# Routing of a mixture of experts placed inside the attention loop, one and two batches behind it

**Profile.** How to read it: one execution, slowest core, us unless ns; L and a number is a source line. 1 busy time by engine, 2 the same in 40 slices (tenths; PEclk the granted TensorE clock), 3 DMA queues, 4 the chain that set the end, 5 groups by cost and what they waited for, 6 DMA issues and landing times. The chain is left out here.

```text
span 1416.3 us, 24450 instructions
## 1 busy us (share of the span) xinstructions
PE 1116.8 (79%) x5291; PEld 642.4 (45%) x5292; DVE 824.6 (58%) x1920; ACT 628.9 (44%) x1512; POOL 772.7 (55%) x770
## 2 busy tenths in 40 slices
PE   5599579999999999974867677339999999999400
PEld 1355112333333333323534344228888878888300
DVE  4465489888888888405765554214444444444297
ACT  1345027676776776762443343014444444444200
POOL 0010026666666666761777777725555555555386
PEclk9799569999999999995786776769999999999755
DMA  6878969549449455014455544948544454454297
GB/s 143 171 258 301 162 88 107 91 64 121 70 69 132 63 75 92 2 60 146 167 200 190 183 176 178 273 113 286 153 149 147 149 154 146 150 150 138 104 419 308
DMA packets 126685, 217.61 MB, mean 154 GB/s; under 512 B 19929, under 2 KB 95280, under 8 KB 125508
## 3 DMA queue, kind: packets, MB, share of 16 engines
q1 hardware_dynamic: 100716, 160.48, 47.6%
q0 software_dynamic: 19968, 50.77, 9.9%
q10 hardware_dynamic: 5952, 5.79, 1.3%
HBM read 128.31 MB, written 92.84 MB: 156 GB/s over the span
## 5 line engine op out<-in xcount | busy, mean ns | idle before, releaser
L723 POOL TENSOR_TENSOR at_pr<-at_pr,near 128x436 f32<-128x436 f32 (+1 forms) x256 | 285.1, 1118 | 182.3 <-ACT at_pr L664 178.7
L594 DVE TENSOR_REDUCE at_nm<-at_s 128x1 f32<-128x512 f32 x512 | 321.0, 683 | 58.9 <-PE at_s L741 55.9
L664 ACT ACTIVATE at_pr<-at_st 128x512 f32<-128x512 f32 x512 | 271.8, 598 | 113.6 <-PE at_st L755 113.0
L1416 POOL DMA_INDIRECT y<-ex_y,ex_x x224 | 220.5, 984 | 182.1 <-issue 111.5
L1495 PE MATMUL ex_up<-weights,ex_xT 128*128 x896 | 235.0, 385 | 5.2 <-issue 5.2
L1029 POOL DMA_INDIRECT slots<-rt_rows,rt_slots x192 | 187.9, 978 | 75.5 <-issue 73.7
L741 PE MATMUL at_s<-ks,qs 96*128 96x512 bf16 x512 | 204.5, 405 | 30.5 <-PEq L229 16.4
L755 PE MATMUL at_st<-qs,ks 111*128 111x512 bf16 x512 | 192.0, 385 | 6.4 <-ACT at_pr L664 6.3
L1495 PEld LDWEIGHTS ex_up<-weights,ex_xT 128*128 128x128 f32 x896 | 167.6, 191 | 40.8 <-issue 19.6
L1459 DVE TENSOR_TENSOR ex_h<-ex_sg,ex_up 128x128 f32<-128x128 f32 x224 | 64.4, 288 | 205.7 <-ACT ex_sg L1437 203.0
L1437 ACT ACTIVATE ex_sg<-ex_up 128x128 f32<-128x128 f32 x224 | 62.2, 278 | 210.8 <-PE ex_up L1495 210.8
(11 more groups left out here) (159 smaller groups left out, 1280.8 us busy)
## 6 DMA issues: line engine op xcount, KB each, us to landing
ex_x<-slots SPq DMA_DIRECT2D x224, 130.0 KB, 2.1
yy<-y SPq DMA_DIRECT2D x8, 2304.0 KB, 23.3
parts<-pr_parts SPq DMA_DIRECT2D x8, 1536.0 KB, 5.7
qs<-parts SPq DMA_DIRECT2D x96, 128.0 KB, 7.2
ks<-parts SPq DMA_DIRECT2D x96, 128.0 KB, 7.8
weights<-in_experts SPq DMA_DIRECT2D x8, 1536.0 KB, 8.3
acc<-x SPq DMA_DIRECT2D x16, 512.0 KB, 4.2
yy<-y SPq DMA_DIRECT2D x8, 768.0 KB, 25.1
```

What stands on the lines that cost most here:

```text
L594: v.reduce_max(nm[:, j:j + 1], sp_[j % 3][:, :], X, negate=True).then_inc(c["mx"].sem, 1)
L664: s.activation(pr[k % 4][:, j, :], st_[m % 3][:, :], ACT.Exp).then_inc(c["ex"].sem, 1)
L723: g_.tensor_tensor(pr[k % 4][:, :, lo:hi], pr[k % 4][:, :, lo:hi], near[:, h:h + 2, at:at + hi - lo], ALU.mult).then_inc(c["mul"].sem, 1)
L1416: g.indirect_dma_start(sc["y"], bass.IndirectOffsetOnAxis(ap=x[u][:, E + 1:E + 2].bitcast(U32), axis=0), y[u % YR][:, :], None, bounds_che ...
```

**Old kernel.**

- time, median of 3 runs (lowest to highest): 1417.58 us (1414.69 to 1420.22)
- profiled execution: span: 1416.3 us
- TensorE matmul busy: 1116.8 us (79%)
- VectorE busy: 824.6 us (58%)
- GpSimd busy: 772.7 us (55%)
- ScalarE busy: 628.9 us (44%)
- instructions: 24450

**Computes.**

```python
x = x + attention(layernorm(x), ctx)          # 16 heads of 16, relative position bias, softmax, Wo
h = layernorm(x)
scores = sigmoid(h @ gate.T)                  # tokens x 32
sfc = scores + e_score_correction_bias
_, gidx = top_k(sfc.reshape(T, 8, 4).max(-1), 4)
_, topk_idx = top_k(where(group mask of gidx, sfc, 0), 6)
tw = 2.5 * scores[topk_idx] / sum(scores[topk_idx])
routed = sum over chosen e: tw_e * (silu(h @ gate_e.T) * (h @ up_e.T)) @ down_e.T
shared = (silu(h @ sg.T) * (h @ su.T)) @ sd.T
x = x + routed + shared
```

**Patch.** Routing's work is dealt out over the chunks of the attention loop: the norm, the gate's logits and the choice of a batch one batch later, counts and scatters two batches later, the shared expert in both. Two more rounds of the loop follow the eight, for routing alone. All routing products share one PSUM bank (z); scores keep two banks, transposed scores three. x1 stays in SBUF (two buffers) and is not written to DRAM. A scattered row is no longer copied six times with its own weight and place: each token has one row of 256 values and 32 pairs (weight, place), and the experts stage picks its expert's pair by a register. silu becomes a tanh form. The results' rows in DRAM are ordered by partition. Expert weights take the memory of the bias, query and key stacks, and are loaded when those are done. The loops are unrolled.

```diff
-ROWW = E + 4
+ROWW = E + 2 * NE
+RT_STATS, RT_RSTD, RT_XN, RT_XT, RT_LG, RT_CHOOSE, RT_COUNT, RT_SCATTER = 12, 13, 14, (15, 16), 18, 20, 0, 8
+def shared_at(n, k):
+    for b in (n - 1, n - 2):
+        if 0 <= b < B:
+            begins = {(B + 1, 2 + 6 * t): t for t in range(TB)} if b == B - 1 else \
+                {(b + 1, 20): 0, (b + 1, 26): 1, (b + 2, 2): 2, (b + 2, 8): 3}
+            if (n, k) in begins:
+                return b, begins[n, k]
+    return None
...
-        sp_ = [ps(f"s{i}", [P, S]) for i in range(3)]
+        sp_ = [ps(f"s{i}", [P, S]) for i in range(2)]
         st_ = [ps(f"st{i}", [P, S]) for i in range(3)]
+        z = ps("z", [P, S])
+        def batches(n):
+            return (n - 1 if 1 <= n <= B else None), (n - 2 if n >= 2 else None)
...
-                v.reduce_max(nm[:, j:j + 1], sp_[j % 3][:, :], X, negate=True).then_inc(c["mx"].sem, 1)
+                v.reduce_max(nm[:, j:j + 1], sp_[j % 2][:, :], X, negate=True).then_inc(c["mx"].sem, 1)
+                        if k == RT_STATS:
+                            stats(b1)
+                        if k == RT_XN:
+                            normalise(b1)
+                        if RT_CHOOSE <= k < RT_CHOOSE + 10:
+                            choosing(b1, 2 if k < RT_CHOOSE + 9 else 1)
+                    if b2 is not None and k in (RT_COUNT + 1, RT_COUNT + 2, RT_COUNT + 3):
+                        choosing(b2, 2 if k < RT_COUNT + 3 else 4)
+                    up, down = shared_at(n, k - 1), shared_at(n, k - 5)
+                    if up:
+                        gate_hidden(*up)
+                    if down:
+                        add_shared(*down)
...
+                s.activation(sg[:, :], z_up[:, 0, :], ACT.Tanh, scale=0.5).then_inc(r["silu"].sem, 1)
...
+            for n in range(B + 2):
+                b1, b2 = batches(n)
+                for k in range(CH):
+                    if n < B:
+                        near_bias(n, k)
+                    if b1 is not None and k == RT_RSTD:
+                        norm(b1)
+                    if b2 is not None and k >= RT_SCATTER:
+                        scatter(b2, k - RT_SCATTER)
...
-                if j == 0 or j >= 3:
-                    t.wait_ge(c["mx"].sem, c["mx"].value(n, max(j - 2, 0)))
+                t.wait_ge(c["mx"].sem, c["mx"].value(n, j - 1))
+                        if k in RT_XT:
+                            rows_back(b1, RT_XT.index(k))
+                        if k == RT_LG:
+                            logits(b1)
+                    if b2 is not None and k == RT_COUNT:
+                        count(b2)
+                    back, down = shared_at(n, k - 2), shared_at(n, k - 4)
+                    if back:
+                        hidden_back(*back)
+                    if down:
+                        shared_down(*down)
...
+            def choice(n, u, at, used):
+                column = entry(v, 2, n, 2 * (NE - 1))
+                v.wait_ge(step("x_in", u).sem, at("x_in", u))
+                v.tensor_copy(wi[u][:, :], x[u][:, bass.ds(column + E, 2)]).then_inc(step("wi", u).sem, 1)
...
-        y_rows = sc["y"].rearrange("(n t p j) e -> n p t (j e)", t=TB, j=TOPK, p=P)
+        y_rows = sc["y"].rearrange("(n p t j) e -> n p t (j e)", t=TB, j=TOPK, p=P)
```

More of the change, by code:

```diff
@@ L498, in near_range, with route_counts, attend @@
     return max(lo, 0), min(hi, S), max(lo, 0) - lo
-def attend(nc, a, sc, c, passed, ident, identb, near, qs, ks, acc, acc_in):
+def route_counts(count, sem):
+    return dict(
+        once=sem("rt_once"), init=sem("rt_init"), end=sem("rt_end"), pads=sem("rt_pads"), padrow=sem("rt_padrow"),
+        tab=sem("rt_tab"), tiles=sem("rt_tiles"), dummy=sem("rt_dummy"), base_out=count("rt_base_out", 16),
+        scat=[count(f"rt_scat{u}", 16 * TB * TOPK, 0) for u in range(2)],
+        stats=count("rt_stats", 8), rstd=count("rt_rstd", 2), xn=count("rt_xn", TB), tp=count("rt_tp", 2),
+        xT=count("rt_xT", 2), lg=count("rt_lg"), ex=count("rt_ex"), r=count("rt_r", R_STEPS),
+        cnt=count("rt_cnt"), up=count("rt_up", TB), silu=count("rt_silu", TB), h=count("rt_h", 2 * TB),
+        ht=count("rt_ht", TB), hT=count("rt_hT", TB), dn=count("rt_dn", TB), base=count("rt_base", TB),
+    )
+R_SELECTED = 22
+R_CHOSEN = 29
+R_COUNTED = 31
+R_STEPS = 37
+T_LAST = 16
+def attend(nc, a, sc, c, r, passed, ident, identb, near, qs, ks, tiles, weights, weights_in):
     with ExitStack() as es:
@@ L504, in sb, with rt, pair @@
             return es.enter_context(nc.sbuf_tensor("at_" + name, shape, dt))
+        def rt(name, shape, dt=F32):
+            return es.enter_context(nc.sbuf_tensor("rt_" + name, shape, dt))
+        def pair(name, shape, dt=F32):
+            return [rt(f"{name}{u}", shape, dt) for u in range(2)]
         def ps(name, shape, dt=F32):
@@ L526, in _, with pad @@
+        def pad(eng, experts):
+            with eng.Fori(experts.start // 4, experts.stop // 4) as e4:
+                for e in range(4):
+                    at = eng.value_load(padidx[0:1, bass.ds(e4 * 4 + e, 1)], min_val=0, max_val=PADS - P)
+                    eng.dma_start(sc["slots"][bass.ds(at, P), :], padrow[:, :]).then_inc(r["pads"], 16)
         @block.sync
         def _(sp):
-            def stacks(n, odd, half):
-                load_stacks(sp, sc, qs, ks, c["stack"], n, odd, half)
@@ L546, in residual @@
             def residual(n):
[L547 to L551, removed]
+                sp.wait_ge(r["base_out"].sem, r["base_out"].value(n - 2))
+                sp.dma_start(x1[n % 2][:, :, :], x_rows[n]).then_inc(c["res"].sem, 16)
+            sp.dma_start(wo[:, :, :], a["wo"].rearrange("(c p) e -> p c e", p=P)).then_inc(c["once"], 16)
@@ new lines, in _ @@
+            values_in(0)
+            load_stacks(sp, sc, qs, ks, c["stack"], 0, 0, 1)
+            maxima(0, 0)
+            load_stacks(sp, sc, qs, ks, c["stack"], 1, 1, 0)
+            for dst_, src in ((gate, a["gateT"].rearrange("(c p) e -> p c e", p=P)), (wsh, a["shared"]), (wsd, a["shared_dn"]),
+                              (ebias, a["ebias"].to_broadcast([P, NE])), (earlier, a["earlier"].rearrange("p (i j) -> p i j", j=NG)),
+                              (regions, a["regions"]), (before32, a["before"])):
+                sp.dma_start(dst_[tuple(slice(None) for _ in dst_.shape)], src).then_inc(r["once"], 16)
@@ L552, in batch @@
+            for n in range(B):
+                if n + 1 < B:
                     sp.wait_ge(c["v"].sem, c["v"].value(n))
                     values_in(n + 1)
-                maxima(n, odd, 1)
-                if not last:
+                maxima(n, 1)
+                if n + 1 < B:
                     sp.wait_ge(c["st"].sem, c["st"].value(n - 1))
-                    stacks(n + 1, 1 - odd, 1)
-                if not first:
-                    store(n - 1)
+                    load_stacks(sp, sc, qs, ks, c["stack"], n + 1, (n + 1) % 2, 1)
+                if n >= 2:
+                    store_base(n - 2)
@@ L561, in batch @@
                 residual(n)
[L562 to L567, removed]
-            sp.dma_start(wo[:, :, :], a["wo"].rearrange("(c p) e -> p c e", p=P)).then_inc(c["once"], 16)
-            values_in(0)
[L571 to L586, removed]
+                if n + 2 < B:
+                    sp.wait_ge(c["st"].sem, c["st"].value(n, CH))
+                    load_stacks(sp, sc, qs, ks, c["stack"], n + 2, n % 2, 0)
@@ new lines, in _ @@
+                if n + 1 < B:
+                    maxima(n + 1, 0)
+            sp.wait_ge(c["st"].sem, c["st"].value(B - 1))
+            sp.wait_ge(c["mul"].sem, c["mul"].value(B - 1))
+            for i in range(B):
+                part = slice(i * (NE // B * WE), (i + 1) * (NE // B * WE))
+                sp.dma_start(weights[:, part], a["experts"][:, part]).then_inc(weights_in, 16)
+            store_base(B - 2)
+            sp.wait_ge(r["padrow"], 1)
+            sp.dma_start(sc["slots"][PADS:PADS + P, :], padrow[:, :]).then_inc(r["dummy"], 16)
@@ L588, in _ @@
+            sp.wait_ge(r["end"], 1)
+            pad(sp, range(NE // 2, NE))
+            store_base(B - 1)
+            sp.wait_ge(r["base_out"].sem, r["base_out"].value(B - 1))
+            sp.wait_ge(r["tiles"], 16)
+            sp.wait_ge(r["dummy"], 16)
+            sp.wait_ge(r["pads"], 16 * NE)
         @block.vector
@@ L623, in add_residual @@
                     v.wait_ge(c["res"].sem, c["res"].value(n))
[L624 to L628, removed]
+                half_ = x1[n % 2][:, 2 * i:2 * i + 2, :]
+                v.tensor_add(half_, mp[:, :, :].rearrange("p a b -> p (a b)").rearrange("p (t e) -> p t e", e=E), half_).then_inc(c["x1"].sem, 1)
@@ new lines, in stats @@
+            def stats(b):
+                v.wait_ge(c["x1"].sem, c["x1"].value(b))
+                v.wait_ge(r["rstd"].sem, r["rstd"].value(b - 1))
+                for t in range(TB):
```

(184 more changed lines are left out.)

660 lines of the change are left out of this document (221 added, 439 removed).

**Estimate beforehand.** TensorE was taken to bound attention and GpSimd's scatters routing; overlapped, batches 55, 70, 420 and 74, scatters two times 33 and tables 12 made 697 us, ending at 897 instead of 933: 36 us less, likeliest 1381 us, range 1340 to 1430.

**Outcome.** The edit cost 1.6% of the run time.

The kernel after the change takes 1442.43 us (median of 4 runs, 1436.54 to 1445.26) beside 1418.9 us for the kernel before in the same comparison: the ratio is 1.0158, with a 95% interval of 1.0125 to 1.0191, so the change makes the kernel slower by 1.6%. The forecast was 1381 us.

What follows compares the result with a forecast made beforehand.

Steps and rivals of the forecast that it cites:

- batch 7, no scores: Attention loop after batch 6: batch 7, without scores, was put at 74 us.
- The end of the routing: Behind the loop: two times 33 us for the last scatters on GpSimd, and 12 us for tables.
- Batch 0: First batch of the attention loop, counted from 200 us on: put at 55 us.
- The full batch: Loop batches carrying routing: three engines at 63 to 72 us, taken as 84 us each, five making 420 us.
- TensorE's work: In a full batch of the loop: TensorE's 53 us grow by some 19 us through routing.
- The mis-sized term: VectorE in a full batch: its 46 us grow by some 17 us, fewer operations as the hit table goes.
- The strongest way to the other side: Loop: in-order queues lock step through two banks; full batch 95 us, 75 us added, about 1455 us; slower given 0.16.
- Batch 1: Second batch of the attention loop: put at 70 us.
- a start of the experts at 933 us: Experts' start, behind routing: about 933 us before the change, 897 us after, 36 us less.

**Why the prediction was wrong.**

The forecast was 1381 us, 36 us faster; measured were 1442 us, 1.6% slower. In the profiled executions the stretch from the loop's begin to the experts' first product was forecast at 697 us and took 768.3 us (199.6 to 967.9 us), where the kernel before took 748.3 us. The sum was off most at the two ends of the loop: the stretch behind it came out 36.8 us longer than forecast and batch 0, which has no routing, 17.5 us longer; the five full batches together came out 19.7 us longer. The sum's terms, one by one:

| term | forecast, us | measured, us |
|---|---|---|
| batch 0, no routing in it | 55 | 72.5 |
| batch 1 | 70 | 73.8 |
| batches 2 to 6, full ones | 420 | 439.7 |
| batch 7, no scores | 74 | 67.5 |
| end: scatters of two batches, tables | 78 | 114.8 |

**The main cause.** The change had some 202 us to win, as the stretch behind the loop shrank from 316.8 to 114.8 us, and paid 222 us for it in a loop that grew from 431.5 to 653.5 us, since TensorE was already busy 53 of every 55 us there. Of the 222 us, 151.5 are TensorE's own busy time (414.1 to 565.6 us, at a mean granted clock of 0.91 instead of 1.00) and 70.5 are time in which it stands still (17.4 to 87.9 us). The forecast had the loop at 619 us and the stretch behind it at 78 us. Two places outside the full batches, which it had not counted, were enough for the loss. With ScalarE's last 16 pads (transfers that write padding rows into the experts' slots) dealt over the last round the time fell from 1.6% to 0.26% above the kernel before, 18.7 us; with the third score bank given back to the scores it fell by 12.8 us; with both the kernel took 1415.44 us and was 0.3% faster than before. They aren't all that is missing to the 36 us of the forecast: GpSimd's scatters cost a full batch 10 us (told below), an estimated 50 us in five, which is also more than the whole loss.

**The end of the routing** was the term with the largest error, 37 us, and the step that failed first. It counted GpSimd's scatters (two times 33 us) and 12 us of tables, and no chain beside them. In the last round the shared expert of the last batch goes tile by tile through one bank (z, shared by all routing products), and ScalarE issued 16 pads and wrote the tile table, 27 us in all, ahead of the first tile's copy; the experts began at 968 us, 34 us behind the last scatter's start. With the pads dealt out they began at 948 us. The trace shows another 12.9 us in which GpSimd stood still between scatters (866 to 879 us), since the norm of the last batch comes ahead of the other scatters in its order; that was not tried.

**Batch 0** was put at 55 us. The forecast tied the two score banks to VectorE's delays in batches with routing, and batch 0 has none. In the kernel before, with two score banks and no other edit, batch 0 went from 57.7 to 71.9 us, and with three banks in the kernel after it went from 72.5 to 61.1 us. Most of it is clock: with two banks the granted clock came to stay at its upper level some 20 us later, and the same 283 products kept TensorE busy 64.8 us instead of 54.4 us. The forecast had no term for that.

**The full batch** was forecast at 84 us and took 88.8 us, as a mean of five 87.9. TensorE's work was right: 72 us were forecast, 76.5 us measured at a clock of 0.90, and 71.3 us with the scatters left out, at 0.98. The mis-sized term is VectorE's: 63 us forecast, 72.1 us measured. Its small operations between GpSimd's were taken at the times they have in the routing stage of before. In the loop a batch's four normalisations took 4.51 us where they took 1.48 us in the last round, and the scale of the gate's exponentials took 1.53 us where it took 0.23 us. Moved to ScalarE, the normalisations gave back 3.5 us a batch and 14.8 us in all; with the scatters left out a batch took 78.9 us, TensorE being busy 5.2 us less and standing still 4.7 us less. So GpSimd's scatters cost the loop 10 us a full batch, though GpSimd itself is idle 27 of 88.8 us. That 84 us were as near as this owes something to luck: they were taken above the fullest engine's 72 us without a sum for the waits.

**The strongest way to the other side**, which the forecast gave as in-order queues that lock step through the two score banks, with 95 us a batch, was half right. The queues do lock step: TensorE waited 12.3 us a full batch, 4.7 us for the shared expert's rows, 4.3 us for the maxima, 3.0 us for the normalised rows. But the score banks are not the link: with three of them a full batch stayed at 88.8 us, and TensorE waited 15.5 us for VectorE, 10.8 of them at routing products in the bank z, which stand between the scores in its program order. Whether a second bank for these would shorten the batch wasn't tried.

**Batch 1** was 4 us off, and batch 7 came out 6.5 us shorter than forecast. The forecast's gain was besides counted from a start of the experts at 933 us, where the kernel before starts them at 944.6 us; the larger room did not change the side.

**What to carry to other kernels.**

Work that is moved into a loop costs its full time on an engine that is already busy there; what it can win is the idle time of the others, so the first sum is the fullest engine's busy time with the new work in it, and the second each engine's small operations at the durations that they have beside the loop's other work. Where the loop is left, write down every engine's program order by hand: a transfer that is issued ahead of a copy, or a norm ahead of scatters, is cheap in a full loop and stands in the open in the last round. A buffer taken from one stream can be missed most where the loop starts (14 us in batch 0 here, 2.8 us in a middle batch of the kernel without routing), so the steady state alone doesn't price it.

**What the runs showed of the hardware.**

Some of VectorE's short operations took three to eight times as long when one of GpSimd's bias multiplies ran or came up meanwhile, and then ended just behind it. The scale of the logits' exponentials (line 751 of after) over all eight batches, min/median/max:

```profile
L751 DVE TENSOR_SCALAR rt_sig<-rt_ex x8: 226/1525/1530, 316.4 to 889.5; 128x128 f32<-128x128 f32 x8
```

The same line of the kernel without scatters in the loop:

```profile
L749 DVE TENSOR_SCALAR rt_sig<-rt_ex x8: 226/1210/1210, 317.1 to 830.5; 128x128 f32<-128x128 f32 x8
```

With multiplies alone it takes 1.21 us, with multiplies and scatters 1.53 us, and 0.23 us in the last round, where no multiply is left. All seven long scales of after end 0.1 us behind the end of a multiply. Scatters alone do not do it: in the last round four normalisations ran beside one scatter (880.47 to 881.69 us) in 0.41 to 0.50 us each, where one in a full batch took 2.02 us from 557.47 us, during a scatter, to 559.48 us, behind the multiply that ended at 559.32 us. Row maxima (0.68 us) and reciprocals (0.95 us) kept their times. The Trainium skill, page SBUF — State Buffer, section "SBUF: two separate sides", says that VectorE and GpSimd share a pair of ports that one of them holds for a whole instruction, against VectorE's operations in a mode with two ports or with two inputs from SBUF; the cast that ended at 522.01 us, just behind a multiply from 521.00 to 521.97 us, agrees. By that rule alone a scatter would hold them as well; the four normalisations beside a scatter speak against it, and why a multiply that follows a scatter holds an operation from before its own start (520.54 us) isn't settled.

The granted clock fell to the lower of its two levels (1.2 and 2.4 GHz) in short stretches of every full batch: 0.90 in the mean, 0.98 without scatters, 1.00 in the kernel before, where TensorE had stood still 1.6 us of a batch and not 12.3 us. By the same two runs the fall makes TensorE's work longer by about 5 us a batch (76.5 us busy, 71.3 us without scatters, for the same 373 products), which comes on top of the waits.
